# A graph stack of four layers: the step lists of layers 0, 1 and 2 in another order

**Trace summary.** The page is one execution under the profiler, slowest core; times in us unless marked ns, Lnnn a source line. Parts: engine busy times, 40 slices in busy tenths (PEclk is TensorE's granted clock), DMA queues, the critical chain, the costliest instruction groups (busy, mean ns, idle before and its releaser), DMA issues.

```text
span 2755.1 us, 43154 instructions
## 1 busy us (share of the span) xinstructions
PE 2700.7 (98%) x13410; PEld 2253.4 (82%) x13410; DVE 1990.3 (72%) x4568; ACT 1010.2 (37%) x1841; POOL 1019.9 (37%) x1912
## 2 busy tenths in 40 slices
PE   7999999999999999999999999999999999999999
PEld 5888888888888788888888887888888888888887
DVE  6767776776677667676767677778777776767676
ACT  4443444344444433333434342222222223333332
POOL 5444444444444633333334352221221223333332
PEclk9999999999999999999999999999999999999999
DMA  4111111111111211111111121111111112323222
GB/s 130 41 44 42 36 40 44 42 36 40 42 43 52 79 58 40 57 40 57 40 57 44 53 90 49 57 57 48 57 54 51 57 53 84 96 84 95 82 94 76
DMA packets 126793, 161.26 MB, mean 59 GB/s; under 512 B 53408, under 2 KB 53408, under 8 KB 126752
## 3 DMA queue, kind: packets, MB, share of 16 engines
q1 hardware_dynamic: 121856, 151.84, 17.3%
q10 hardware_dynamic: 4896, 8.92, 1.1%
HBM read 93.60 MB, written 67.11 MB: 58 GB/s over the span
## 4 chain that ended last, share of the span: by engine, by line
PE 88%; DVE 8%; issue 2%; ACT 1%; POOL 1%; DMA 1%; SPq 0%; DVEq 0%; ACTq 0%; POOLq 0%
PE ps L393 26%; PE ps L395 26%; PE ps L394 25%; PE ps L409 4%; PE ps L422 4%; DVE row_lo L885 2%; DVE wide L760 1%; PE ps L411 1%; DVE col_lo L762 1%; DVE stats L770 1%; DVE wide L881 1%; ACT row_hi L576 1%; POOL w_lo L1064 0%; DVE row_lo L756 0%; ACT row_hi L579 0%
## 5 line engine op out<-in xcount | busy, mean ns | idle before, releaser
L393 PE MATMUL ps<-w_hi,col_hi 128*128 128x512 f32 x3072 | 1232.7, 401 | 4.2 <-DVE adj_both L756 1.5
L395 PE MATMUL ps<-w_hi,col_lo 128*128 128x512 f32 x3072 | 1200.7, 391 | 0.0
L394 PE MATMUL ps<-w_lo,col_hi 128*128 128x512 f32 x3072 | 1197.5, 390 | 0.0
L395 PEld LDWEIGHTS ps<-w_hi,col_lo 128*128 128x128 f32 x3072 | 577.0, 188 | 125.7
L393 PEld LDWEIGHTS ps<-w_hi,col_hi 128*128 128x128 f32 x3072 | 577.4, 188 | 118.0 <-DVE col_lo L762 4.9
L394 PEld LDWEIGHTS ps<-w_lo,col_hi 128*128 128x128 f32 x3072 | 578.9, 188 | 107.2 <-issue 0.2
L1076 POOL TENSOR_TENSOR var_eps<-moments,eps_ln 128x1 f32<-128x1 f32 x256 | 58.4, 228 | 1143.2 <-DVE moments L773 1143.2
L579 ACT ACTIVATE col_hi<-ps 128x512 fp32r<-128x512 f32 x384 | 223.3, 590 | 321.4 <-PE ps L411 225.2
L756 DVE TENSOR_TENSOR row_lo<-ps,row_hi 128x512 fp32r<-128x512 f32 x256 | 175.6, 686 | 188.8 <-ACT row_hi L579 188.2
L579 ACT ACTIVATE row_hi<-ps 128x512 fp32r<-128x512 f32 x256 | 152.1, 594 | 391.6 <-PE ps L395 390.1
L409 PE MATMUL ps<-adj_both,row_hi 128*128 128x256 f32 x1024 | 251.5, 328 | 19.8 <-DVE row_lo L885 19.7
(11 more groups left out here) (129 smaller groups left out, 3436.8 us busy)
## 6 DMA issues: line engine op xcount, KB each, us to landing
out<-x_res SPq DMA_DIRECT2D x256, 256.0 KB, 2.0
x_in<-out SPq DMA_DIRECT2D x192, 256.0 KB, 2.7
x_in<-x SPq DMA_DIRECT2D x64, 256.0 KB, 2.6
adj_in<-adj_t SPq DMA_DIRECT2D x96, 64.0 KB, 2.3
raw<-w ACTq DMA_DIRECT2D x12, 256.0 KB, 2.8
raw<-wk ACTq DMA_DIRECT2D x12, 256.0 KB, 2.7
raw<-w0a SPq DMA_DIRECT2D x8, 256.0 KB, 4.7
raw<-w0b SPq DMA_DIRECT2D x8, 256.0 KB, 2.8
```

Source lines behind the costliest of these rows:

```text
L393: nc.tensor.matmul(out_ap, lhs_hi, rhs_hi, start=start, stop=False)
L394: nc.tensor.matmul(out_ap, lhs_hi, rhs_lo, start=False, stop=False)
L395: return nc.tensor.matmul(out_ap, lhs_lo, rhs_hi, start=False, stop=stop)
```

**Timings so far.**

| what | value |
|---|---|
| median of three runs | 2755.52 us (2754.08 to 2756.44) |
| profiled execution, its own time | 2756.89 us |
| its span in the trace | 2755.1 us |
| TensorE matmuls busy | 2700.7 us (98%), 13410 matmuls |
| TensorE weight loads busy | 2253.4 us (82%) |
| VectorE busy | 1990.3 us (72%) |
| ScalarE busy | 1010.2 us (37%) |
| GpSimd busy | 1019.9 us (37%) |
| granted TensorE clock | 0.998 of full speed |
| chain that ended last | TensorE 88%, VectorE 8% |

**Computes.**

```python
def _L0_gnn_ref(x, adj, W1, b1, gamma, beta, W2, b2):   # layer 0, x is h
    h = relu(hypergraph_conv(x, adj, W1, b1))           # 512 -> 1024
    h = layer_norm(h, gamma, beta)
    return hypergraph_conv(h, adj, W2, b2) + x          # 1024 -> 512
def _gcn_layer(x, adj, W, b):                           # layer 1: three of these, 512 -> 512,
    support = einsum('bnf,fh->bnh', x, W)               # relu after the first two
    return einsum('bnm,bmh->bnh', adj, support) + b
# layer 2: alpha = A * exp(leaky_relu(sj + si + ab)), transition = alpha / rowsum,
#          H = sum over k < 3 of (transition^k X) Wk[k] + bk[k], then relu
# layer 3: relu(concat(x, adj x / deg) W^T)
```

**Modification.** The lists of layers 0 (`order_hyper`), 1 (`order_gcn`) and 2 (`order_diffuse`) hold the same steps in another order. The list of layer 3 stays, and so does every engine's code. The order of TensorE's own steps changes in places, that of the helpers' steps in more.

```diff


@@ -37,67 +37,48 @@
 
 
 def order_hyper():
     return [
-        ("resid", 0), ("lin1", 0), ("mid", 0), ("lin1", 1), ("hprep_n", 0), ("midnorm", 0), ("mid", 1), ("adj0", 3),
-        ("midnorm", 1), ("adj0hi", 3), ("resid", 1), ("hprep_n", 1), ("lin1", 2), ("residb", 0), ("stats_n", 0),
-        ("tra", 0), ("mid", 2), ("stats_n", 1), ("resid", 2), ("norm_n", 0), ("tra", 1), ("lin1", 3), ("hprep_n", 2),
-        ("midnorm", 2), ("resid", 3), ("trb", 0), ("residb", 1), ("mid", 3), ("residb", 2), ("lina", 0), ("lina", 1),
-        ("tra", 2), ("hprep_n", 3), ("trb", 1), ("midnorm", 3), ("stats_n", 2), ("linb", 0), ("norm_n", 1),
-        ("trb", 2), ("residb", 3), ("stats_n", 3), ("binc_n", 0), ("lina", 2), ("tra", 3), ("binc_n", 1), ("linb", 1),
-        ("binc_n", 2), ("adjb", 0), ("linb", 2), ("lina", 3), ("split_n", 0), ("trb", 3), ("adjb", 1), ("norm_n", 2),
-        ("norm_n", 3), ("binc_n", 3), ("split_n", 1), ("hyp_n", 0), ("split_n", 2), ("adjb", 2), ("linb", 3),
-        ("hyp_n", 1), ("adj0_n", 0), ("hyp_n", 2), ("adjb", 3), ("adj0hi_n", 0), ("adj0_n", 1), ("adj0_n", 2),
-        ("hyp_n", 3), ("split_n", 3), ("adj0hi_n", 1), ("deg_n", 0), ("adj0hi_n", 2),
+        ("resid", 0), ("resid", 1), ("lin1", 0), ("mid", 0), ("lin1", 1), ("hprep_n", 0), ("mid", 1), ("midnorm", 0),
+        ("adj0", 3), ("stats_n", 0), ("adj0hi", 3), ("stats_n", 1), ("midnorm", 1), ("lin1", 2), ("residb", 0),
+        ("hprep_n", 1), ("mid", 2), ("resid", 2), ("tra", 0), ("hprep_n", 2), ("norm_n", 0), ("tra", 1), ("resid", 3),
+        ("midnorm", 2), ("lin1", 3), ("trb", 0), ("lina", 0), ("residb", 1), ("lina", 1), ("mid", 3), ("residb", 2),
+        ("tra", 2), ("trb", 1), ("hprep_n", 3), ("linb", 0), ("midnorm", 3), ("norm_n", 1), ("binc_n", 0), ("trb", 2),
+        ("stats_n", 2), ("residb", 3), ("lina", 2), ("binc_n", 1), ("tra", 3), ("stats_n", 3), ("adjb", 0),
+        ("binc_n", 2), ("split_n", 0), ("linb", 1), ("linb", 2), ("lina", 3), ("trb", 3), ("adjb", 1), ("norm_n", 2),
+        ("hyp_n", 0), ("split_n", 1), ("split_n", 2), ("norm_n", 3), ("adjb", 2), ("binc_n", 3), ("linb", 3),
+        ("hyp_n", 1), ("hyp_n", 2), ("adj0_n", 0), ("adj0_n", 1), ("adj0hi_n", 0), ("adjb", 3), ("adj0_n", 2),
+        ("hyp_n", 3), ("adj0hi_n", 1), ("split_n", 3), ("deg_n", 0), ("adj0hi_n", 2),
     ]
 
 
 def order_gcn():
     return [
-        ("lin0", 0), ("resid", 0), ("adj0", 3), ("resid", 1), ("lin0hi", 0), ("adj0hi", 3), ("lin0", 1),
-        ("lin0hi", 1), ("adj1", 0), ("lin0", 2), ("adj1hi", 0), ("adj1", 1), ("lin0hi", 2), ("adj1hi", 1),
-        ("lin0", 3), ("stats_n", 0), ("lin0hi", 3), ("adj1", 2), ("resid", 2), ("lin1", 0), ("lin1hi", 0),
-        ("adj1", 3), ("adj1hi", 2), ("lin1", 1), ("resid", 3), ("adj1hi", 3), ("lin1hi", 1), ("stats_n", 1),
-        ("adj2", 0), ("lin1", 2), ("stats_n", 2), ("adj2hi", 0), ("lin1hi", 2), ("adj2", 1), ("adj2hi", 1),
-        ("asplit_n", 0), ("stats_n", 3), ("norm_n", 0), ("lin1", 3), ("split_n", 0), ("lin1hi", 3), ("adj2", 2),
-        ("adj2hi", 2), ("lin2", 0), ("norm_n", 1), ("norm_n", 2), ("asplit_n", 1), ("asplit_n", 2), ("adj2", 3),
-        ("split_n", 1), ("split_n", 2), ("adj2hi", 3), ("lin2", 1), ("norm_n", 3), ("lin2", 2), ("adj0_n", 0),
-        ("adj0_n", 1), ("adj0hi_n", 0), ("asplit_n", 3), ("adj0hi_n", 1), ("adj0_n", 2), ("split_n", 3),
-        ("adj0hi_n", 2), ("lin2", 3),
+        ("lin0", 0), ("lin0hi", 0), ("lin0", 1), ("resid", 0), ("adj0", 3), ("adj0hi", 3), ("adj1", 0), ("lin0hi", 1),
+        ("lin0", 2), ("resid", 1), ("adj1hi", 0), ("lin0hi", 2), ("adj1", 1), ("adj1hi", 1), ("lin0", 3),
+        ("lin0hi", 3), ("resid", 2), ("lin1", 0), ("stats_n", 0), ("lin1hi", 0), ("adj1", 2), ("adj1hi", 2),
+        ("lin1", 1), ("adj1", 3), ("resid", 3), ("adj1hi", 3), ("lin1hi", 1), ("adj2", 0), ("stats_n", 1),
+        ("lin1", 2), ("stats_n", 2), ("lin1hi", 2), ("adj2hi", 0), ("adj2", 1), ("asplit_n", 0), ("norm_n", 0),
+        ("lin1", 3), ("adj2hi", 1), ("lin1hi", 3), ("norm_n", 1), ("adj2", 2), ("adj2hi", 2), ("norm_n", 2),
+        ("asplit_n", 1), ("asplit_n", 2), ("split_n", 0), ("lin2", 0), ("stats_n", 3), ("adj2", 3), ("split_n", 1),
+        ("split_n", 2), ("adj2hi", 3), ("lin2", 1), ("adj0_n", 0), ("lin2", 2), ("adj0_n", 1), ("adj0hi_n", 0),
+        ("norm_n", 3), ("adj0_n", 2), ("asplit_n", 3), ("adj0hi_n", 1), ("adj0hi_n", 2), ("split_n", 3), ("lin2", 3),
     ]
 
 
 def order_diffuse():
     return [
-        ("tr", 3), ("lin2", 0), ("sj", 0), ("diag", 3), ("resid", 0), ("alpha", 0), ("sj", 1), ("lin2", 1),
-        ("lin2", 2), ("tt", 0), ("alpha", 1), ("sj", 2), ("alpha", 2), ("stats_n", 0), ("lin2", 3), ("sj", 3),
-        ("norm_n", 0), ("resid", 1), ("lin1", 0), ("tt", 1), ("resid", 2), ("adj1", 0), ("lin0", 0), ("score_n", 0),
-        ("resid", 3), ("tt", 2), ("lin1", 1), ("adj1", 1), ("lin0", 1), ("stats_n", 1), ("alpha", 3), ("stats_n", 2),
-        ("adj0", 0), ("norm_n", 1), ("tr_n", 0), ("lin1", 2), ("tt", 3), ("adj0", 1), ("norm_n", 2), ("tr_n", 1),
-        ("diag_n", 0), ("stats_n", 3), ("score_n", 1), ("adj1", 2), ("lin0", 2), ("score_n", 2), ("lin1", 3),
-        ("adj1", 3), ("adj0", 2), ("norm_n", 3), ("diag_n", 1), ("tr_n", 2), ("lin0", 3), ("diag_n", 2), ("adj0", 3),
-        ("score_n", 3),
+        ("resid", 0), ("tr", 3), ("lin2", 0), ("sj", 0), ("sj", 1), ("alpha", 0), ("lin2", 1), ("alpha", 1),
+        ("lin2", 2), ("tt", 0), ("stats_n", 0), ("norm_n", 0), ("sj", 2), ("diag", 3), ("lin2", 3), ("resid", 1),
+        ("lin1", 0), ("alpha", 2), ("tt", 1), ("adj1", 0), ("lin0", 0), ("tt", 2), ("resid", 2), ("sj", 3),
+        ("resid", 3), ("score_n", 0), ("lin1", 1), ("stats_n", 1), ("adj1", 1), ("stats_n", 2), ("lin0", 1),
+        ("alpha", 3), ("adj0", 0), ("norm_n", 1), ("adj0", 1), ("tr_n", 0), ("lin1", 2), ("tt", 3), ("norm_n", 2),
+        ("stats_n", 3), ("tr_n", 1), ("adj1", 2), ("score_n", 1), ("lin0", 2), ("score_n", 2), ("lin1", 3),
+        ("adj1", 3), ("diag_n", 0), ("norm_n", 3), ("adj0", 2), ("lin0", 3), ("adj0", 3), ("diag_n", 1), ("tr_n", 2),
+        ("score_n", 3), ("diag_n", 2),
     ]
 
 
 def order_mean():
     return [
         ("asplit", 0), ("resid", 0), ("wb", 0), ("asplit", 1), ("wa", 0), ("asplit", 2), ("tr", 3), ("stats_n", 0),
         ("asplit", 3), ("resid", 1), ("wb", 1), ("ag", 0), ("norm_n", 0), ("wb", 2), ("wb", 3), ("wa", 1),

```

**Predicted.** The prediction took TensorE, busy for 98% of the span, to bound the kernel. Its sum was 2755.5 - 19.7 (layer 1's wait) + 4.5 (new short waits) = 2740.3 us; likeliest time 2741 us, range 2732 to 2757.

**Outcome.** Faster: a run takes 0.85% less time than it did.

The changed kernel takes 2732.04 us (median of four runs, 2731.76 to 2732.37) against 2755.47 us for the kernel before on the same chips: 23.4 us less, a ratio of 0.9915 with a 95% interval of 0.9898 to 0.9933.

The account below looks back on a forecast made before the run.

Parts of the forecast that it names:

- The wait of 1.24 us in each group of layer 1: Layer 1, line 409: TensorE waits for VectorE's row_lo of line 885, 19.7 us in 16 pieces, nearly all to go.
- A statistics pass in front and a collision with GpSimd: Layer 1, slot 3: statistics at 1005.84 precede the bias; the low part takes 1.76 us beside a GpSimd row_lo.
- both moves: Layer 1: stats_n 3 and split_n 0 go behind slot 3's low part, so the 0.68 us pass and collision leave the chain.
- The low part will be ready 0.6 us before TensorE wants it: Layer 1, slot 3: by the worked-through queues the low part is ready some 0.6 us before TensorE wants it.
- The term for layer 1: Layer 1: the returning wait at line 409 nearly all goes, entered in the sum as 19.7 us saved.
- New short waits: Two likely new waits, at adj0_n 2 (2 us in all) and at layer 0's adj0_n 1 (2.5 us), 4.5 us in the sum.
- The place in layer 0: Layer 0: adj0_n 1 follows hyp_n 1 more closely, a new wait of about 0.15 us a group, 2.5 us.
- The other wait: adj0_n 2 has only one mix between it and lin2 2, whose final pass it needs: about 0.1 us a group, 2 us.
- Layer 2 gets no new wait: Layer 2 is reshuffled too, with no wait before and, as far as the prediction saw, none after.
- The way to a slower kernel: Slot 3's 0.6 us margin is missing: old wait stays, about 1 us a group opens in layers 0 and 2, 2776 us.

**Why the prediction was right or wrong.**

The main cause of the gain is the place of one VectorE pass in layer 1. The list of before let VectorE do stats_n 3, a statistics pass of 0.68 us for the next group, before the bias of slot 3, whose low part (the remainder that the float32 product needs beside ScalarE's high part) TensorE was soon to want. Moving only that step behind the low part made the kernel before take 2732.4 us, against 2732.0 us with all three new lists; the new list of layer 1 alone took 2731.0 us, and the new lists of layers 0 and 2 alone 2756.1 us (kernel before: 2755.5).

*The wait of 1.24 us in each group of layer 1 goes: right.* The prediction took this from the 19.7 us in 16 pieces that TensorE waited for the low part, and after the change the wait is gone.

*A statistics pass in front and a collision with GpSimd make that wait: right, and the collision is the larger part.* The VectorE low part took 1.76 us beside a GpSimd pass and 0.68 us after the change. With only the GpSimd step (split_n 0) moved away the group of layer 1 fell from 45.60 to 44.52 us and the kernel took 2739.8 us; with only the statistics moved the group fell to 44.06 us. The prediction named both moves as the remedy. It didn't see that the second hangs on the first: GpSimd's small steps of stats_n 3 stood ahead of its split_n 0 and held it until 1007.95 us, so the delay on one engine made the collision on two. With the statistics alone moved, GpSimd's pass ran at 1002.51 us and was over before VectorE's began at 1004.85.

*The low part will be ready 0.6 us before TensorE wants it: right.* After the change the low part is ready 0.85 us before TensorE takes it up.

*The term for layer 1 is 19.7 us: too small by 5 us.* The new list of layer 1 alone gave 24.6 us. The matmul row counts a wait from the modelled end of the last matmul. But matmuls follow each other every 0.23 us while each lasts 0.39, so a pause also loses the overlap of 0.16 us and costs about 1.40 us for 1.24 shown: the matmul at 1009.83 us started 1.63 us after the one in front of it, and not 0.23. The group fell by 1.44 us, and 16 times that is 23.0 us. The weight loads' idle of 1.66 us at the same place errs on the other side. The rest is single, and in part an estimate: behind a pause of 2.24 us at the passage to layer 2, the kernel before ran 3.4 us at half clock (1.2 instead of 2.4 GHz), worth up to 1.7 us, and the changed one, with a pause of 1.60 us, did not. Of the seven kernels of this study the half-clock stretch came in the four whose pause was 2.2 to 2.3 us, which took 24.6 to 25.1 us for that passage, and not in the three with 1.6 to 1.7 us, which took 23.0 to 23.5. No run takes the half clock away by itself, so its share stays open. The windows of the kernel before (PE, weight loads, VectorE, ScalarE, GpSimd busy, then the granted clock, DMA share, GB/s):

```profile
1666.00:1672.00 6.00, 3.76 (x19) 2.86 (x18) 5.60 (x19) 0.40 (x2) 0.00 (x0) 1.00 0.24 87
1672.00:1676.00 4.00, 4.00 (x12) 3.15 (x11) 2.84 (x10) 1.61 (x5) 0.00 (x0) 0.57 0.00 0
```

and of the changed kernel around the same passage:

```profile
1640.00:1660.00 20.00, 17.77 (x81) 14.29 (x81) 17.19 (x57) 4.84 (x11) 4.18 (x8) 1.00 0.21 62
```

*New short waits cost 4.5 us: wrong as a net sum.* The place in layer 0 was right: adj0_n 1 follows hyp_n 1 too closely, and TensorE waits 0.36 us in 15 groups. Its size was not: 0.15 us a group was forecast, and the group grew by 0.44 us, 6.6 us in all. The estimate doesn't name what the trace shows: VectorE, in order, first makes another low part (0.69 us, for adjb 3) and only then the one that adj0_n 1 wants. With adj0_n 1 put back behind adjb 3 the changed kernel took 2729.0 us, 3.1 us less, and the group fell to 55.54 us. It didn't fall to the 55.36 of before, for there a wait of 0.17 us for ScalarE came out that TensorE's later arrival had covered in the changed kernel. The other wait, adj0_n 2 on the final pass of slot 2, was forecast at 2 us and hardly exists: no wait of a matmul, and 1.1 us of idle weight loads in 7 groups. What the prediction never looked at are the last groups, where the layers meet: layer 0's fell from 58.4 to 55.8 us and layer 2's from 43.4 to 41.4. So layers 0 and 2 together cost 0.5 us by the medians (2756.1 against 2755.6 us with their new lists alone), not 4.5.

*Layer 2 gets no new wait: right.* Its group took 41.51 us before and 41.47 after.

*The way to a slower kernel, with the old wait kept and new ones of 1 us a group in layers 0 and 2: did not come about.* Its price of 16 us covers the 16 groups of one layer; for both it would have been 32.

The forecast point of 2741 us was 9 us too high: 5 us from the size of the layer-1 term and 4 us from the net of the others, and both erred the same way. The measured 2732.04 lies 0.04 us inside the lower edge of the range of 2732 to 2757 us, less than the 0.6 us by which the runs of this kernel differ. The mechanism was foreseen; that the time still fell into the range is luck.

**What to carry to other kernels.**

Where TensorE is busy for 98% and the engines run in-order queues, look for the wait that returns in every group, and walk back on the releasing engine to the first pass in front of it that nobody needs soon; a pass of 0.68 us there cost 1.54 us a group (45.60 to 44.06 us with it moved alone), since the delay also moved work of another engine into its way. Price such a pause by the time from group to group, or by the matmul row's idle plus the lost overlap, and check the weight loads' waits, since short pauses show only there. Look at the last group of each loop apart: here two such groups gave back 4.6 us of the 6.6 that a new wait had cost.

**What the runs showed of the hardware.**

A VectorE pass of line 885 reads wide and row_hi, both in SBUF. In the kernel before the fastest took 657 ns and the slowest 1770 ns:

```profile
L885 DVE SCALAR_TENSOR_TENSOR row_lo<-wide,row_hi x128: 657/692/1770, 935.5 to 1646.3; 128x512 fp32r<-128x512 f32 x128
```

while a pass of the same size that reads one of its two tiles from PSUM stayed the same in all 256 cases, 98 of them beside a GpSimd low part of line 1064:

```profile
L760 DVE TENSOR_TENSOR wide<-ps,col_hi x256: 656/681/693, 37.3 to 1649.9; 128x512 f32<-128x512 f32 x128
```

In layer 1 of the kernel before one GpSimd low part began at 1007.95 and ended at 1009.23; VectorE's began at 1008.01 and ended at 1009.77, 0.54 us behind it. It looks blocked rather than slowed, and the other cases bear this out: in that kernel 33 passes of line 885 began 0.06 to 0.52 us after a GpSimd pass that read SBUF, and every one ended 0.55 us after GpSimd's end. Those beside GpSimd's pass of line 1130 took 1.32 to 1.34 us, in the kernel with only the statistics moved too, where TensorE's matmuls didn't wait for a low part of this line at all.

The Trainium skill says so ("SBUF — State Buffer", section "SBUF: two separate sides"): the two engines share a port pair by an exclusive lock, and a VectorE operation with two SBUF inputs blocks, or is blocked by, a GpSimd operation that reads SBUF, for the whole instruction. The trace agrees with its 1.76 us against 0.69, GpSimd having begun first.

GpSimd can lose as well. Where a line-885 pass and a GpSimd pass on a 128x128 tile started together (1002.20, in the kernel with only the GpSimd low part moved), VectorE took its 0.68 us and GpSimd 1.00 instead of 0.46. Short VectorE passes that read one SBUF tile slowed too: in the changed kernel layer 0's binc passes, 0.28 us alone, took 0.72 and 1.32 us in 15 groups beside GpSimd's low parts. VectorE idled 0.28 us behind them for ScalarE, so they held up nothing for TensorE.
